# Two layers of attention and routed experts on one core: the first norm on one activation table, finer routing steps, slots on GpSimd, 1/std on VectorE

## The chip, the cores and the metric

The kernel runs on one core of a Trainium2 chip. The metric is the device time of one execution in microseconds (us), the median of several runs. A core has five engines that run their own instruction queues in order: TensorE (matmuls, PE in the profile, with its weight loads as PEld), VectorE (DVE), ScalarE (ACT), GpSimd (POOL) and SyncE (SP, which issues DMAs). They meet only through semaphores.

## The reference, cut to what matters

x is [16, 512, 128] in float32. Each of two layers computes `x = x + attention(xn) * silu(ffn(xn))`, where `xn` is the layer norm of x.

```
layer 0: softmax(q k^T / sqrt(128)) v per block of 512 tokens, one head
         ffn: logits = xn @ gate_w + b; e = the larger index of the top two; 2 * (gelu(xn @ w1[e] + b1[e]) @ w2[e] + b2[e])
layer 1: linear attention with 16 heads of 8: softplus of normalised q and k
         ffn: softmax router, top 1; gate * (relu(xn @ W1[e] + b1[e]) @ W2[e] + b2[e])
```

## The kernel before

**Blocks, units, tiles.** There are 16 blocks of 512 tokens (NB), the batches of the reference; `K` = 4 tiles of 128 tokens each. The norm stage works in units of two blocks (NU = 8) and bodies of two units (NJ = 4). Every product in half precision is three matmuls of high and low float16 halves (`product`, L1141 to L1143); so each intermediate needs a high half (a ScalarE Copy) and a low half (a VectorE subtraction).

**Norm stage** (`norm_stage`, once in each queue). VectorE: `statistics` and `variance` of the next pair of units, then `halves` (float16 halves of the normalised rows) with `rstd` between them. ScalarE: `normalised` (one Identity for each 128 rows), `inv_std` of the next pair (Ln, Exp and Square of 16 values: a first value of 1/std that `rstd` improves by one Newton step), `to_sbuf` (copies the transposes of the pair before out of PSUM). TensorE: `logits` of the pair before, then the transposes (`turn`, L1166). VectorE then adds the bias (`keep_logits`). The last unit is normalised on VectorE. In layer 1 the stage first applies Silu to all eight units of the experts' result (`silu_of`), loads the set with Ln and Exp, and VectorE forms the new x (`finished_x`) ahead of the statistics. In layer 0 nothing chooses the sets: the compiler puts a table load before Ln and one before Exp wherever the active set lacks them.

**Attention of layer 0.** Per block b: T = M x^T (`t_of`, with ScalarE's `t_high` and VectorE's `t_low`), V (`v_of`, `v_high`, `v_low`), and four units q of 128 queries: `scores`, `row_max` (VectorE), `softmax_exp` (ScalarE), transposes of the probabilities (`turn`), their halves, `weigh`, `result`. Unit number u = 4 b + q, 64 in all. VectorE does routing work at chosen units, named in a table:

```
beside = {0: begin, 1: exclude, 3: rest, 4: hot, 7: ranks, 11: totals, 13: starts, 14: expert_tiles,
          16: slots_of_experts, 17: slots_of_tokens, 19: token_slots, 21: tile_experts}
```

**Routing.** `choose` finds each token's expert for one half of the tokens: maximum, mask, first index, exclude, the same again, one-hot. The first half is chosen at the norm's end, the second beside the attention. Two matmuls on the one-hot matrix (`rank_of`, at the end of blocks 1 and 2, in bank 7) give ranks and totals; VectorE copies them out, and `t_of` of blocks 3 and 4 waits for these copies as it uses the same bank. Then come sums over 8 experts x 64 tiles, and at last `pos`, each token's row in the sorted list. When `routed` reaches 3, GpSimd scatters the 64 tiles' rows to DRAM (`scatter`, L411). SyncE waits for all of them and then loads 256 rows at a time, transposed (L316). The experts run over 39 such tiles: TensorE `up`, ScalarE Gelu (L622) or Relu, halves, TensorE `down`, VectorE adds the bias, and GpSimd scatters the result back to the tokens' places. ScalarE's Gelu table is loaded when the attention's last `result` is done. Layer 1 has the same routing in one piece, beside its linear attention.

Of the kernel before, what the change touches and what calls it, by code (L numbers as in the profile page):

```python
# [5 lines left out]
P = 128  # L6
# [6 lines left out]
U32 = mybir.dt.uint32  # L13

# [23 lines left out]
def build(nc, x_d, wq_d, wk_d, wv_d, gate_w, gate_b, ew1, eb1, ew2, eb2, wqkv_d, router_w, router_b,  # L38
# [32 lines left out]
    with ExitStack() as ctx:  # L71
# [3 lines left out]
        def sem(name):  # L75
# [57 lines left out]
        t16 = tv[:, 0:2 * TB].bitcast(F16).rearrange("p (b h n) -> p b h n", b=2, h=2)  # L133
        xnf = tv[:, :].rearrange("p (b k d) -> p b k d", b=2, k=KU)
        v16 = tv[:, 2 * TB:4 * TB].bitcast(F16).rearrange("p (b h k n) -> p b h k n", b=2, h=2, k=K)
# [47 lines left out]
        s_step = sem("s_step")  # L183
        s_out = [sem(f"s_out{p}") for p in range(2)]

        NORM_STEPS = 5
        BESIDE = 3
# [10 lines left out]
                ["silu", "times_att", "added", "under_top", "gate_e"]]  # L198
# [159 lines left out]
        def _(pool):  # L358
# [41 lines left out]

            def scatter(l):

                pool.wait_ge(L[l]["routed"], 3)
# [24 lines left out]
            weights_high(0, ew1, ew2)  # L428
            scatter(0)
# [8 lines left out]
        def _(act):  # L438
            a = nc.scalar

            def norm_stage(l):
# [36 lines left out]
                def body(j):  # L478
# [19 lines left out]
                if l == 1:  # L498
                    act.wait_ge(S["under_top"], 2)
                    a.activation(lg[:], lg[:], ACT.Exp).then_inc(S["gate_e"], 1)  # L500

            def attention():
                S = L[0]

                def t_high(b, p):
                    act.wait_ge(S["t_mm"], b + 1)
                    a.activation(t16[:, p, 0, :], bank[:, 7, :], ACT.Copy).then_inc(S["t_hi"], 1)

                def v_high(b, p):
                    act.wait_ge(S["v_mm"], b + 1)  # L510
                    a.activation(v16[:, p, 0, :, :], bank[:, 7, :].rearrange("p (k d) -> p k d", k=K),
                                 ACT.Copy).then_inc(S["v_hi"], 1)
# [16 lines left out]
                t_high(0, 0)  # L529
                v_high(0, 0)  # L530
# [19 lines left out]
                in_pairs(act, NB, body)  # L550
# [155 lines left out]

# [698 lines left out]
```

## Time and profile before

| | |
|---|---|
| median of 3 runs | 701.03 us (697.51 to 702.61) |
| profiled execution | 700.35 us, span 698.6 us |
| busy TensorE, weight loads | 500.3 us (72%), 408.3 us (58%) |
| busy VectorE | 527.2 us (75%) |
| busy ScalarE | 515.4 us (74%) |
| busy GpSimd | 330.4 us (47%) |

The span is the time from the first to the last instruction; the profiled execution is 1.75 us longer. Roughly, the first norm lasts to 64 us, layer 0's attention to 216, its experts to 340, layer 1's norm to 416, its linear attention to 541, its experts to 665, the final stage to the end. No engine is busy all the time; each stage has its own limit.

### The profile page before, as it was taken

What the parts mean: (1) busy time and instruction counts of PE and PEld (TensorE: products, weight loads), DVE (VectorE), ACT (ScalarE), POOL (GpSimd) and SP (SyncE); (2) the same over time, 40 slices, a digit from 0 to 9 for tenths busy, and PEclk for the clock granted to TensorE, in tenths of its full rate; (3) what the DMA queues carried; (4) which work ended last, traced back from release to release, by engine and by line L of the source; (5) the groups of instructions that cost most, each with busy time, mean ns of one, the idle gap of its engine ahead of it and who ended that gap; (6) DMA issues with size and microseconds to landing.
All of it is one profiled execution on the core that took longest, in us unless ns stands there. A gap on an engine that the chain in (4) does not pass through costs nothing.

```text
span 698.6 us, 18420 instructions
## 1 busy us (share of the span) xinstructions
PE 500.3 (72%) x5427; PEld 408.3 (58%) x5428; DVE 527.2 (75%) x1213; ACT 515.4 (74%) x1163; POOL 330.4 (47%) x338
## 2 busy tenths in 40 slices
PE   1237889999997999999202373777676899999900
PEld 0135567777786888898201351555455788889800
DVE  3866879999994777677379768789988676777728
ACT  3995677888887777677378864789988676767737
POOL 2600000677772767767400410777750276767720
PEclk9975999999999999999855555799999999999965
DMA  7999000133313453433350460222223035433257
GB/s 258 328 247 206 0 2 1 56 107 105 109 65 61 86 88 80 85 80 76 111 194 1 47 75 19 81 83 94 79 83 62 24 76 88 90 78 83 62 192 291
DMA packets 109950, 69.13 MB, mean 99 GB/s; under 512 B 79195, under 2 KB 93601, under 8 KB 109889
## 3 DMA queue, kind: packets, MB, share of 16 engines
q1 hardware_dynamic: 90048, 47.28, 26.7%
q0 software_dynamic: 19840, 21.07, 12.8%
q8 instruction: 33, 0.54, 0.4%
q14 instruction: 29, 0.23, 0.1%
HBM read 30.93 MB, written 33.18 MB: 92 GB/s over the span
## 4 chain that ended last, share of the span: by engine, by line
PE 32%; DVE 25%; ACT 13%; issue 11%; POOL 11%; DMA 4%; SPq 1%; DVEq 1%; ACTq 0%; POOLq 0%
PE bank L1142 11%; PE bank L1141 10%; POOL sorted_rows L411 10%; PE bank L1143 9%; ACT tv L466 3%; ACT slots L475 3%; DVE ss L993 2%; DMA w<-experts_y 2%; ACT pt L622 2%; DVE stats L726 2%; POOL experts_y L422 2%; DVE w L1114 1%; DVE x_sb L1121 1%; DVE pt L972 1%; DVE x_sb L716 1%
## 5 line engine op out<-in xcount | busy, mean ns | idle before, releaser
L422 POOL DMA_INDIRECT experts_y<-prob,ids x156 | 171.3, 1098 | 108.8 <-DVE prob L1084 63.9
L411 POOL DMA_INDIRECT sorted_rows<-xn,pos x128 | 132.8, 1037 | 162.8 <-DVE pos L912 124.4
L622 ACT ACTIVATE pt<-bank,b 128x256 f32<-128x256 f32 x312 | 122.4, 474 | 58.6 <-PE bank L1143 38.4
L1141 PE MATMUL bank<-w,h 128*128 x624 | 121.0, 218 | 5.3 <-DVE h L1078 3.9
L1142 PE MATMUL bank<-w,h 128*128 x624 | 118.4, 218 | 0.1
L1143 PE MATMUL bank<-w,h 128*128 x624 | 118.4, 218 | 0.0
L1141 PE MATMUL bank<-xgt,w 128*128 128x256 f16 x312 | 85.1, 273 | 6.0 <-DVE h L1076 3.7
L1143 PE MATMUL bank<-xgt,w 128*128 128x256 f16 x312 | 85.1, 273 | 0.0
L1142 PE MATMUL bank<-xgt,w 128*128 128x256 f16 x312 | 85.0, 273 | 0.0
L1074 DVE CAST h<-pt 128x512 f16<-128x512 f32 x78 | 35.7, 458 | 50.0 <-ACT pt L622 50.0
L1141 PEld LDWEIGHTS bank<-w,h 128*128 128x128 f16 x624 | 60.3, 97 | 15.5 <-issue 12.4
L1078 DVE TENSOR_TENSOR h<-pt,h 128x512 f16<-128x512 f32 x78 | 54.0, 692 | 15.2 <-ACT h L630 13.6
L1142 PEld LDWEIGHTS bank<-w,h 128*128 128x128 f16 x624 | 60.3, 97 | 6.5 <-issue 0.2
L1166 PE MATMUL bank<-ident,xn 128*128 128x128 f16 x256 | 27.8, 305 | 50.0 <-DVE xn L775 50.0
L1143 PEld LDWEIGHTS bank<-w,h 128*128 128x128 f16 x624 | 60.5, 97 | 0.0
L1076 DVE TENSOR_TENSOR h<-pt,h 128x512 f16<-128x512 f32 x78 | 55.1, 707 | 2.7
L1166 PEld LDWEIGHTS bank<-ident,xn 128*128 128x128 f16 x256 | 25.7, 144 | 50.6 <-DVE xn L775 50.6
L630 ACT ACTIVATE h<-pt 128x512 f16<-128x512 f32 x78 | 49.2, 631 | 4.2
L1141 PE MATMUL bank<-tv,pt 128*128 128x128 f16 x256 | 46.4, 220 | 6.0 <-DVE pt L972 5.3
L972 DVE TENSOR_TENSOR pt<-bank,pt 128x512 f16<-128x512 f32 x64 | 43.7, 683 | 7.6 <-ACT pt L545 6.7
L950 DVE TENSOR_REDUCE nmax<-bank 128x1 f32<-128x512 f32 x64 | 44.0, 687 | 7.0 <-PE bank L1143 5.7
L517 ACT ACTIVATE prob<-bank,nmax 128x512 f32<-128x512 f32 x64 | 43.6, 681 | 5.5 <-DVE nmax L950 5.0
(195 smaller groups left out, 1453.6 us busy)
## 6 DMA issues: line engine op xcount, KB each, us to landing
sorted_rows<-slots SPq DMA_DIRECT2D x2, 5031.0 KB, 36.4
w<-experts_y SPq DMA_DIRECT2D x16, 512.0 KB, 7.0
x_sb<-in_L_attn_x SPq DMA_DIRECT2D x8, 512.0 KB, 6.6
h<-in_L_ffn_w SPq DMA_DIRECT2D x16, 256.0 KB
h<-in_L_ffn_W SPq DMA_DIRECT2D x16, 256.0 KB, 3.0
out<-x_sb SPq DMA_DIRECT2D x16, 256.0 KB, 2.7
experts_y<-prob,ids POOLq DMA_INDIRECT x156
w<-in_L_ffn_w POOLq DMA_DIRECT2D x16, 128.0 KB, 27.4
```

The lines of the kernel that those rows point to most:

```text
L411: g.indirect_dma_start(rows_d[l][:, :], bass.IndirectOffsetOnAxis(pos[:, t:t + 1], 0), xn16[:, t, :], None).then_inc(L[l][f"scat{t % 4}"], 16)
L422: g.indirect_dma_start(y_d[l][:, :], bass.IndirectOffsetOnAxis(ids[:, r, t:t + 1], 0), y_sb[:, s % 4, t, :], None, bounds_check=NT * P - 1 ...
L622: a.activation(h32[:, g, c * TS:c * TS + TS], bank[:, 2 + 2 * (r % 2) + g, c * TS:c * TS + TS], ACT.Gelu if l == 0 else ACT.Relu, bias=b1[ ...
L630: a.activation(h16[:, r % 2, 0, 2:4, :].rearrange("p c n -> p (c n)"), h32[:, 1, :], ACT.Copy).then_inc(S["h_hi"], 1)
L950: v.tensor_reduce(nmax[:, q:q + 1], bank[:, q, :], AX.X, ALU.max, negate=True).then_inc(S["rmax"], 1)
L972: v.tensor_tensor(pt16[:, q % 2, 1, :, :], bank[:, 4 + q % 2, :].rearrange("p (k n) -> p k n", k=K), pt16[:, q % 2, 0, :, :], ALU.subtract ...
L1076: v.tensor_tensor(lo[:, 0, :], h32[:, 0, :], hi[:, 0, :], ALU.subtract).then_inc(S["h_lo"], 1)
L1078: v.tensor_tensor(lo[:, 1, :], h32[:, 1, :], hi[:, 1, :], ALU.subtract).then_inc(S["h_lo"], 1)
L1141: pe.matmul(out, left(0), right(0), start=start, stop=False)
L1142: pe.matmul(out, left(0), right(1), start=False, stop=False)
L1143: return pe.matmul(out, left(1), right(0), start=False, stop=stop)
L1166: m = pe.transpose(dst[:, h, k, :], hl[:, i * K + k, h, :], ident16[:])
```

## The change

- Layer 0's norm: ScalarE asks once, ahead of the norm, for the set that holds both Ln and Exp.
- The T product of block 0 goes into body 2 of the norm, its V product into body 3, in the TensorE, ScalarE and VectorE queues; the scores of units 0 and 1 stand before the logits of the last two norm units. `t16` and `v16` get their own memory.
- Choosing the first half's experts moves behind the norm, between the first row maxima; begin of the second half stands ahead of the attention's body. The steps beside the attention are split finer.
- The copies of ranks and totals out of PSUM go from VectorE to ScalarE.
- The operations that form `pos` in layer 0 go to GpSimd, ahead of its scatter: the reduction over 8 experts becomes three additions of halves and a copy. They start when `expert_tiles` is done (unit 15).
- Layer 1's norm: VectorE forms 1/std itself, from the bits of the variance and three Newton steps (eleven operations in place of three), without ScalarE. ScalarE applies Silu to four units before the norm and to the others inside it; the set with Ln and Exp is loaded after the norm.

```diff
 def slots_of_first_layer():                                   # new, on GpSimd, before scatter(0)
+    pool.wait_ge(L[0]["routed"], 3)
+    g.tensor_tensor(incl, incl, tot, ALU.subtract).then_inc(s_slots, 1)
+    pool.wait_ge(s_slots, 1)
+    g.tensor_tensor(inc_v, inc_v, delta.unsqueeze(2).to_broadcast([P, E, NT]), ALU.add).then_inc(s_slots, 1)
+    pool.wait_ge(s_slots, 2)
+    g.tensor_tensor(tt, te, rank.rearrange("p (t e) -> p t e", e=E), ALU.add).then_inc(s_slots, 1)
+    pool.wait_ge(s_slots, 3)
+    g.tensor_tensor(tt, tt, onehot[:], ALU.mult).then_inc(s_slots, 1)
+    pool.wait_ge(s_slots, 4)
+    g.tensor_tensor(tt[:, :, 0:4], tt[:, :, 0:4], tt[:, :, 4:8], ALU.add).then_inc(s_slots, 1)
+    pool.wait_ge(s_slots, 5)
+    g.tensor_tensor(tt[:, :, 0:2], tt[:, :, 0:2], tt[:, :, 2:4], ALU.add).then_inc(s_slots, 1)
+    pool.wait_ge(s_slots, 6)
+    g.tensor_tensor(tt[:, :, 0:1], tt[:, :, 0:1], tt[:, :, 1:2], ALU.add).then_inc(s_slots, 1)
+    pool.wait_ge(s_slots, 7)
+    g.tensor_copy(pos[:].unsqueeze(2), tt[:, :, 0:1]).then_inc(s_slots, 1)
+    pool.wait_ge(s_slots, 8)
...
 # ScalarE, norm_stage, body(j)
-                    if within(j + 1, NJ):
+                    if l == 0 and within(j + 1, NJ):
                         inv_std(j + 1)
+                    if l == 0 and j == NJ - 2:
+                        t_high(0, 0)
+                    if l == 0 and j == NJ - 1:
+                        v_high(0, 0)
+                    if l == 1 and within(j + 2, NJ):
+                        for p in range(2):
+                            silu_of(2 * j + 4 + p)
                     if within(j - 1, NJ):
                         for p in range(2):
                             to_sbuf(2 * j - 2 + p, p)
...
-                if l == 1:
-                    for u in range(NU):
+                if l == 0:
+                    nc.scalar.preload_act_table_set("natural_log_exp_and_others")
+                    inv_std(0)
+                else:
+                    for u in range(4):
                         silu_of(u)
-                    nc.scalar.preload_act_table_set("natural_log_exp_and_others")
-                inv_std(0)
...
                 if l == 1:
+                    nc.scalar.preload_act_table_set("natural_log_exp_and_others")
                     act.wait_ge(S["under_top"], 2)
...
 # ScalarE, attention, body, between result(u - 2) and softmax_exp(u + 1)
+                        if isinstance(b, int) and b in (2, 3) and q == 0:
+                            counts(b - 1)
...
 # VectorE, norm_stage
+                def rstd_from_bits(j):
+                    v.tensor_scalar(y.bitcast(I32), nw_v[:].bitcast(I32), -0.5, float(RSQRT_SEED + 7 * 2 ** 22),
+                                    ALU.mult, ALU.add).then_inc(S["newton"], 1)
+                    for i in range(NEWTON):
+                        dve.wait_ge(S["newton"], first + 3 * i + 1)
+                        v.tensor_tensor(w, y, y, ALU.mult).then_inc(S["newton"], 1)
+                        dve.wait_ge(S["newton"], first + 3 * i + 2)
+                        v.scalar_tensor_tensor(out=w, in0=w, scalar=-0.5 / D, in1=nw_v[:], op0=ALU.mult, op1=ALU.mult
+                                               ).then_inc(S["newton"], 1)
+                        dve.wait_ge(S["newton"], first + 3 * i + 3)
+                        v.scalar_tensor_tensor(out=y, in0=w, scalar=1.5, in1=y, op0=ALU.add, op1=ALU.mult
+                                               ).then_inc(S["newton"], 1)
...
                         variance(j + 1)
+                        if l == 1:
+                            rstd_from_bits(j + 1)
                     if j == NJ - 1:
                         normalised(NU - 1)
                     halves(2 * j, 0)
-                    if within(j + 1, NJ):
+                    if l == 0 and within(j + 1, NJ):
                         rstd(j + 1)
                     halves(2 * j + 1, 1)
+                    if l == 0 and j == NJ - 2:
+                        t_low(0, 0)
+                    if l == 0 and j == NJ - 1:
+                        v_low(0, 0)
...
 # VectorE, attention
-                t_low(0, 0)
-                v_low(0, 0)
+                begin, exclude, top_mask, rest, hot = choose(0, 0)
+                begin()
+                for u in range(NU - 4, NU - 2):
+                    logits_of(0, u, u % 2)
+                exclude()
+                top_mask()
+                rest()
                 row_max(0, 0)
+                logits_of(0, NU - 2, 0)
                 row_max(1, 1)
+                logits_of(0, NU - 1, 1)
+                hot()
+                begin, exclude, top_mask, rest, hot = choose(0, 1)
+                begin()
+                beside = {0: exclude, 1: top_mask, 3: rest, 5: hot, 13: starts, 14: expert_counts, 15: expert_tiles,
+                          17: tile_marks, 19: tile_experts}
...
 # TensorE, norm_stage
                 def body(j):
+                    if l == 0 and j == NJ - 2:
+                        t_of(0)
+                    if l == 0 and j == NJ - 1:
+                        v_of(0)
                     if within(j - 1, NJ):
...
                 for p in range(2):
+                    if l == 0:
+                        pe.wait_ge(S["xts"], NU - 1)
+                        scores(0, p, p, 0)
                     logits(NU - 2 + p, p)
```

## Rows read from the trace of the kernel before

Times are us from the span's start. In a timeline row the first two numbers are start and duration.

**Rows 1.** Chain of waits in order of time: start, duration, what.

```profile
67.06 0.70 DVE tv L940
...
124.87 1.04 POOL sorted_rows L411
...
214.10 1.29 SPq L316
```

**Rows 2.** Timeline of ScalarE in the first norm.

```profile
12.52 1.28 ACT L455 ACT_TABLE_LOAD   x1
13.81 0.22 ACT L455 ACTIVATE nw_y<-nw_y 128x16 f32<-128x16 f32 x1
...
54.20 3.62 ACT L475 ACTIVATE slots<-bank 128x2048 f16<-128x2048 f16 x2
59.95 3.65 ACT L475 ACTIVATE slots<-bank 128x2048 f16<-128x2048 f16 x2 [2.12 <-PE bank L1166]
```

**Rows 3.** Timeline of VectorE, row maximum of unit 2.

```profile
73.64 0.69 DVE L950 TENSOR_REDUCE nmax<-bank 128x1 f32<-128x512 f32 x1 [1.08 <-PE bank L1143]
```

**Rows 4.** Timeline of ScalarE, t_high of batches 1, 5, 6 and 15.

```profile
73.27 0.59 ACT L507 ACTIVATE tv<-bank 128x512 f16<-128x512 f32 x1
...
115.10 0.59 ACT L507 ACTIVATE tv<-bank 128x512 f16<-128x512 f32 x1
...
123.42 0.60 ACT L507 ACTIVATE tv<-bank 128x512 f16<-128x512 f32 x1
...
200.13 0.59 ACT L507 ACTIVATE tv<-bank 128x512 f16<-128x512 f32 x1
```

**Rows 5.** Windows: length, busy us of PE, PEld, DVE, ACT, POOL, granted clock, DMA.

```profile
56.00:60.00 4.00, 2.88 (x67) 2.79 (x68) 3.83 (x8) 1.88 (x3) 0.00 (x0) 0.88 1.20 244
...
68.00:72.00 4.00, 4.00 (x19) 2.12 (x18) 1.48 (x3) 1.28 (x3) 0.00 (x0) 0.50 0.06 9
160.00:180.00 20.00, 20.00 (x224) 15.89 (x223) 18.77 (x40) 17.32 (x44) 15.73 (x15) 1.00 0.36 111
```

**Rows 6.** Waits of TensorE, 60 to 125 us: total, times, longest.

```profile
PE bank L1141 <- DVE xgt L869: 1.5, 1, 1.5
```

**Rows 7.** Groups by line and shape, VectorE's choosing: busy us, mean ns, idle.

```profile
L827 DVE TENSOR_TENSOR xgt<-xgt,from_last 128x256 f32<-128x256 f32 x4 | 1.7, 426 | 0.1
```

**Rows 8.** Timeline of VectorE, the reduction that ends the routing.

```profile
123.90 0.69 DVE L912 TENSOR_REDUCE pos<-xgt 128x64 uint32<-128x512 f32 x1
```

**Rows 9.** Groups by line and shape on GpSimd.

```profile
L382 POOL TENSOR_SCALAR_AFFINE_SELECT headmask<-headmask 128x128 f32<-128x128 f32 x1 | 0.4, 400 | 0.0
...
L375 POOL TENSOR_SCALAR_AFFINE_SELECT ident<-ident 128x128 f32<-128x128 f32 x1 | 0.3, 293 | 0.2 <-POOL token L372 0.2
...
L384 POOL TENSOR_SCALAR_AFFINE_SELECT headcol<-headcol 128x16 f32<-128x16 f32 x1 | 0.2, 195 | 0.0
```

**Rows 10.** Timeline of ScalarE, from layer 0's attention to its experts.

```profile
216.15 1.28 ACT L633 ACT_TABLE_LOAD   x1
218.75 1.57 ACT L622 ACTIVATE pt<-bank,b 128x256 f32<-128x256 f32 x4 [1.32 <-PE bank L1143]
```

**Rows 11.** Timeline of ScalarE, beginning of the second norm.

```profile
359.22 1.28 ACT L492 ACT_TABLE_LOAD   x1
```

**Rows 12.** Timeline of VectorE in the second norm.

```profile
356.36 0.18 DVE L741 SCALAR_TENSOR_TENSOR nw_v<-mv 128x16 f32<-128x16 f32 x1
361.25 0.17 DVE L748 SCALAR_TENSOR_TENSOR nw_w<-nw_w,nw_v 128x16 f32<-128x16 f32 x1 [4.71 <-ACT nw_w L457]
361.46 0.17 DVE L751 SCALAR_TENSOR_TENSOR nw_y<-nw_w,nw_y 128x16 f32<-128x16 f32 x1
361.67 0.17 DVE L754 SCALAR_TENSOR_TENSOR shift<-nw_a,nw_y 128x16 f32<-128x16 f32 x1
...
387.53 0.23 DVE L796 TENSOR_TENSOR lg<-bank,rbias 128x64 f32<-128x64 f32 x1 [1.54 <-PE bank L1143]
```

More of the change, by code:

```diff
@@ L439, in _, with t_high, v_high @@
             a = nc.scalar
+            def t_high(b, p):
+                act.wait_ge(L[0]["t_mm"], b + 1)
+                a.activation(t16[:, p, 0, :], bank[:, 7, :], ACT.Copy).then_inc(L[0]["t_hi"], 1)
+            def v_high(b, p):
+                act.wait_ge(L[0]["v_mm"], b + 1)
+                a.activation(v16[:, p, 0, :, :], bank[:, 7, :].rearrange("p (k d) -> p k d", k=K),
+                             ACT.Copy).then_inc(L[0]["v_hi"], 1)
             def norm_stage(l):
@@ L527, in result, with counts @@
                                  scale=rden[:, q:q + 1]).then_inc(S["att"], 1)
-                t_high(0, 0)
-                v_high(0, 0)
+                def counts(n):
+                    act.wait_ge(S["rank"], n)
+                    if n == 1:
+                        a.activation(scratch[:, 2 * NT * E:3 * NT * E], bank[:, 7, :], ACT.Copy).then_inc(S["routed"], 1)
+                    else:
+                        a.activation(scratch[:, 0:NT * E].rearrange("p (e t) -> p t e", e=E),
+                                     bank[:, 7, :].rearrange("p (t e) -> p t e", e=E), ACT.Copy).then_inc(S["routed"], 1)
                 softmax_exp(0, 0)
@@ L549, in body @@
                             v_high(b + 1, 1 - p)
-                in_pairs(act, NB, body)
+                in_pairs(act, NB, body, peeled=2)
                 result(NB - 1, NT - 2, 2)
@@ L801, in norm_stage, with logits_of @@
                 variance(0)
-                rstd(0)
+                (rstd, rstd_from_bits)[l](0)
                 for j in range(NJ):
                     body(j)
-                for part in choose(l, 0):
-                    part()
-                for u in range(NU - 4, NU):
-                    keep_logits(u, u % 2)
+                if l == 1:
+                    for part in choose(l, 0):
+                        part()
+                    for u in range(NU - 4, NU):
+                        keep_logits(u, u % 2)
+            def logits_of(l, u, p):
+                S = L[l]
+                dve.wait_ge(S["logits"], u + 1)
+                v.tensor_tensor(unit(lg, u), bank[:, 4 + p, 0:KU * E].rearrange("p (k e) -> p k e", k=KU),
+                                rbias[:, l, :].unsqueeze(1).to_broadcast([P, KU, E]), ALU.add).then_inc(S["lg"], 1)
             def choose(l, half):
@@ L845, in begin @@
                     dve.wait_ge(S["lg"], NU // 2 * (half + 1))
-                    top(chosen)
+                    top_mask()
+                    first_of(chosen)
                 def rest():
-                    top(second[:])
+                    first_of(second[:])
                 if l == 0:
-                    return begin, exclude, rest, hot
+                    return begin, exclude, top_mask, rest, hot
                 return begin, hot
@@ L1153, in _, with t_of, v_of, scores @@
             pe.transpose(bank[:, 7, 0:2 * E * C], b1_rows[:], ident32[0:2 * E * C, 0:2 * E * C]).then_inc(s_prep_mm, 1)
+            def t_of(b):
+                past(pe, L[0]["v_lo"], b)
+                if isinstance(b, int) and b in (3, 4):
+                    pe.wait_ge(L[0]["routed"], b - 2)
+                x = xnt(0, b)
+                product(bank[:, 7, :], lambda h: m16[:, h, :], lambda h: x[:, h, :]).then_inc(L[0]["t_mm"], 1)
+            def v_of(b):
+                pe.wait_ge(L[0]["t_lo"], b + 1)
+                x = xnt(0, b)
+                for k in range(K):
+                    m = product(bank[:, 7, k * D:k * D + D], lambda h: x[:, h, k * P:k * P + P],
+                                lambda h: wv16[:, h, :])
+                m.then_inc(L[0]["v_mm"], 1)
+            def scores(b, u, q, p):
+                pe.wait_ge(L[0]["t_lo"], b + 1)
+                past(pe, L[0]["expd"], u - 3)
+                x = xnt(0, b)
+                product(bank[:, q, :], lambda h: t16[:, p, h, q * P:q * P + P],
+                        lambda h: x[:, h, :]).then_inc(L[0]["score"], 1)
             def norm_stage(l):
@@ L1248, in rank_of @@
                               ).then_inc(S["rank"], 1)
-                t_of(0)
-                v_of(0)
-                scores(0, 0, 0, 0)
-                scores(0, 1, 1, 0)
+                pe.wait_ge(S["xts"], NU)
+                pe.wait_ge(S["lg"], NU)
                 def body(b, j, p):
```

123 lines of the change are left out of this document (54 added, 69 removed).

## The prediction

> **What bounds the kernel now.** I read the chain of waits first, in order of time. It names three stretches that this change touches. In the first norm it runs over ScalarE and then, after the norm, through a row of short hand-overs (TensorE product, ScalarE high half, VectorE low half) that begins the attention. From the attention it goes to VectorE's routing, and from the last routing step to GpSimd's 64 scatters and SyncE's first transposing load [rows 1]. So layer 0's experts start when the scatter has ended, not when the attention has. But the attention is only a step behind: ScalarE loads the Gelu table at 216.15, right after the last attention result, and the first Gelu starts at 218.75 [rows 10]. A gain in the scatter alone would be worth 218.75 - 217.43 = 1.3 us; both must move.
>
> What bounds the attention was read from ScalarE's operation that opens each batch (t_high) [rows 4]. From batch 6 on a batch takes (200.13 - 123.42) / 9 = 8.52 us, with TensorE busy for 20.00 of 20 us at full clock [rows 5]: TensorE is the bound and nothing of this change touches it. The five batches before it take 50.15 us, 7.5 more than 5 x 8.52: there VectorE carries the routing beside its own work. The experts, layer 1's linear attention (which outlasts its scatter) and the final stage are untouched; they start earlier or later as a whole.
>
> **First norm.** Three of four pairs of units pay two table loads, the first pays one that is exposed (its other one lies before the data arrive): 7 x 1.28 = 9.0 us of ScalarE time go [rows 2]. Not all of it shortens the norm. I walked the three queues with the durations of before. VectorE is then late for the second pair (it still has the small weights to prepare), so ScalarE idles about 2 us there; ScalarE's copies of pair 1 come 6.1 us earlier. Then batch 0's V product enters TensorE's queue behind the transposes of units 4 and 5, and ScalarE's v_high waits for it ahead of its own copies of units 4 and 5: about 2.7 us of waiting plus 0.6 of work. These copies started at 54.20 and took 3.6 us [rows 2]; they now end at 55.2 instead of 57.8, and with them the norm: gain 2.6 us. Bounds: 0 (the inserted waits eat all) and 6.1.
>
> **Batch 0 inside the norm.** Before, after the last copy (59.95 + 3.65) come the logits, t, t high, t low (67.06), v, v high, v low, and only then the row maxima and unit 0; VectorE takes up the body with the row maximum of unit 2 at 73.64 [rows 1, 3]. After, t and v of batch 0 are done in the norm, the first scores follow the transposes, and choosing the first half's experts fills VectorE's waits. With the order of the new queues: scores 0 at 59.2, unit 1's row maximum at 62.1, then hot and begin (0.6 + 1.8 us, ten operations of the size of [rows 7]; begin was inside the body before), unit 2's row maximum at 64.9: VectorE is 8.7 us earlier. This holds with TensorE at full clock from about 58. The rows show that it was near full at 56 to 60 and at half at 68 to 72, after it had stood idle for the choosing [rows 5]. After, its work from 56 on is nearly without gaps. If it runs at half for about 8 us all the same, it does 4 us less work, of which VectorE's own lag covers 0.6: 3.4 us less gain. I stand nearer to full: 1.0 us less.
>
> **The routing in the attention.** Removed from VectorE inside the body: begin (1.8), both copies of the counts, which go to ScalarE, the three slot operations and the sum, of which the last alone is 0.69 [rows 8]. Left are steps of about 0.9 us each, with 8.52 us of TensorE to hide in per batch. TensorE's wait for the copied counts (1.5 us [rows 6], one in each of two batches) stays, since ScalarE's copy stands right behind the same matmul; ScalarE has 2.7 us of slack in 20 [rows 5], so the copies cost nothing else. Of the 7.5 us I keep 2 x 1.5 for these waits and 1.4 for batches 1 and 4, where the steps of one batch exceed the slack: 3.1 us gained. Bounds 1.5 and 4.5.
>
> Attention side: 8.7 - 1.0 + 3.1 = 10.8 earlier. End of the table load, and with it the first Gelu on this side: 217.43 - 10.8 = 206.6.
>
> **The slots on GpSimd.** The step that starts them (expert_tiles at unit 15) ends about where batch 4's t_high stands plus four operations of 0.2: 115.10 + 0.7 = 115.8 on the old time axis, 105.0 on the new (10.8 earlier). Before, it was the reduction at 123.90 that started the scatter at 124.87 [rows 1, 8]. No row shows a two-input tensor operation on GpSimd. The nearest are one-input ones [rows 9]: 0.29 us for 128 elements, 0.20 for 16, so 0.18 fixed and 0.87 ns per element; the heaviest pattern 0.40. Lower bound, 0.87 ns also for two inputs: 4 operations of 512 elements at 0.63, then 0.40, 0.29, 0.24, 0.24, with 7 hand-overs at 0.16: 4.8 us. Upper bound, four times that per element: 11.4. I take two inputs at twice the one-input price (4 x 1.08 + 0.63 + 0.40 + 0.29 + 0.29 + 1.1 = 7.0), since it is nearest to rows. VectorE's own price for the same work is 0.69 each [rows 8], but what counts here is the engine that has nothing to do before the scatter. Scatter start: 105.0 + 0.15 + 7.0 + 0.4 = 112.5, 12.3 earlier. Its pace is not changed (64 issues, the rest of the way to the first Gelu 218.75 - 124.87 = 93.9). Scatter side: 206.4. The two sides end within 0.2 us of each other, and the attention is the later one by my sum: the first Gelu comes 12.1 us earlier.
>
> The Trainium skill (GPSIMD Engine Reference, Performance versus the Vector engine) speaks against the move: elementwise work belongs on VectorE, GpSimd takes 4497 ns for a two-input add of 2048 elements where VectorE takes 2293. As an estimate from that page the chain would be about 7.8 us, and the scatter side 207.2; no row of before tests it. The skill also prices a switch of table sets at 2.66 us, 1.38 of it a drain (ScalarE: Activation LUTs, What ACT_TABLE_LOAD costs). Seven loads would then be 18.6 us. The trace does not show that drain: the load at 12.52 lasts 1.28 us and the next operation starts 0.01 later [rows 2], so the sum goes by 9.0.
>
> **Second norm.** Before, 1/std of the first pair waits for ScalarE's eight Silus and a table load at 359.22 [rows 11]: the variance is there at 356.36, VectorE goes on at 361.25 [rows 12]. After, VectorE does eleven dependent operations of 0.21 us itself: the last starts at 358.6, instead of 361.67, 3.1 us earlier. The load moves behind the norm, into a wait of 3.5 us, and costs nothing. Each of the three later pairs costs VectorE eight more operations, 3 x 1.6 = 4.9 us, if nothing covers them. What covers them is that VectorE waits 1.54 us for the logits in a pair [rows 12], because ScalarE's copies come late: ScalarE waited for the variance there, which it no longer has to. Walked through, the last copy comes 2.3 us earlier. Bounds: 3.1 and -1.8.
>
> **Sum.** 12.1 + 2.3 = 14.4 of the profiled execution's 700.35 us (its span is 698.6, with 1.75 around it): 686.0. The median of the runs is 701.03, 0.7 above that execution: 686.7 us.
>
> **The rivals.**
> A. GpSimd's chain is dear and the scatter sets the start of the experts. At the upper bound the scatter side moves from 206.4 to 210.8, the gain falls to 8.0 + 2.3: 690.7. With TensorE at half clock too: 693. For it: nothing in the profile bounds the chain from above. Against: the two sides leave it no slack, but the excess must be over 0.2 us to show and over 4 to matter.
> B. The first norm ends no earlier, as ScalarE waits in its queue for V, and TensorE starts the attention at half clock: 686.7 + 2.6 + 2.4 = 691.7. For it: the old norm shows TensorE at half in its second part. Against: TensorE has more to do there than before.
> C. VectorE becomes the bound of the second norm and the added operations show in full: 2.3 becomes -1.8, 690.8.
> D. Slower: the slots on GpSimd take so long that the scatter ends later than before. First Gelu on that side is 199.4 + chain. From a chain of 19.3 us layer 0 gains nothing, from 21.6 the kernel nothing, and at 29 us (10 ns per element, over ten times the row's) it stands 9.6 - 2.3 = 7.3 above the median, at 708. For it: one operation reads expert-major data in tile-major order, a strided pattern that no GpSimd row has. Against: the dearest pattern that has a row costs 0.40 us instead of 0.29 [rows 9].
> E. It doesn't do what it says: a function outside the loaded set brings loads back beside the first norm or between Silu and the norm's operations. At 5 to 9 us of ScalarE it leaves 692 to 698. Against: in the trace Identity and Square run after Exp without a load of their own.
>
> **How the numbers follow.** Forecast 0.55 (own range 682 to 690), A 0.18, B 0.12, C 0.06, D 0.04, E 0.05. A change is told from none at about 1%, that is 7 us: faster is below 694.0. Nearly all of the forecast, A, B and C lie there: 0.88; same 0.08 (most of E, the ends of A and C); slower 0.04 (D). The range reaches from 682 (both sides at their better bounds, the second norm at 3.1) to 694.5 (A with half the clock, part of C).
>
> **What would show it.** In the new profile: one table load ahead of the first norm and no other until the Gelu's; the row maximum of unit 2 near 65; t_high of batch 6 near 111.5; the first scatter near 112 with eight GpSimd operations ahead of it that take 5 to 11 us; the first Gelu near 206.5; then layer 1's norm 2.3 us shorter than before, counted from its first Silu. What makes it wrong: a wait between the three queues in the first norm that I ordered wrongly, a scatter whose pace changes when it starts earlier, or operations on GpSimd outside my bounds.

## The result and the profile after

The changed kernel takes 681.58 us (median of 4 runs, 679.89 to 685.21); the kernel before took 701.40 beside it (697.51 to 702.61). The ratio of the runs is 0.9734, 95% interval 0.9677 to 0.979. That is faster, by 18.7 us on the 701.03 of the table: 682.4. The forecast was 686.7, its range 682.0 to 694.5: the ratio gives a time just inside, the plain median lies 0.4 us below the lower end. The profiled execution has a span of 680.9 us, 17.7 less than before. Where they went, read from five marks of both traces:

| stretch | before | after | gain |
|---|---|---|---|
| start to the first Gelu | 218.75 | 203.69 | 15.06 |
| to the first Silu | 127.73 | 128.30 | -0.57 |
| to the start of the last copies of transposes in layer 1's norm | 64.73 | 62.90 | 1.83 |
| to the first Relu (layer 1's attention) | 135.22 | 134.33 | 0.89 |
| the rest | 152.17 | 151.68 | 0.49 |

**First norm.** Timeline of ScalarE after, from the first table load to the norm's last copies. It answers to [rows 2].

```profile
0.81 1.28 ACT L536 ACT_TABLE_LOAD   x1 [0.66 <-PEq L1490]
12.86 0.22 ACT L492 ACTIVATE nw_y<-nw_v 128x16 f32<-128x16 f32 x1 [10.77 <-DVE nw_v L798]
...
49.85 0.60 ACT L477 ACTIVATE v<-bank 128x512 f16<-128x512 f32 x1 [2.11 <-PE bank L1233]
50.34 3.64 ACT L514 ACTIVATE slots<-bank 128x2048 f16<-128x2048 f16 x2
56.60 3.65 ACT L514 ACTIVATE slots<-bank 128x2048 f16<-128x2048 f16 x2 [2.62 <-PE bank L1279]
```

One load, at 0.81, ahead of the data, and none between it and the copies: the first Ln stands at 12.86, its Exp follows at 13.11. The copies that stood at 54.20 and 59.95 stand at 50.34 and 56.60, 3.9 and 3.35 us earlier, far from the 9.0 us of loads removed. The row at 49.85 says where some of that stayed: ScalarE waits 2.11 us for V, in its queue ahead of its own copies.

**Into the attention.** VectorE's row maximum of unit 2, behind the last of three steps of choosing that now stand ahead of it (answers to [rows 3]).

```profile
63.74 0.42 DVE L919 TENSOR_REDUCE expert<-xgt 128x32 f32<-128x256 f32 x1
64.19 0.69 DVE L1031 TENSOR_REDUCE nmax<-bank 128x1 f32<-128x512 f32 x1
```

ScalarE's t_high of batches 1, 5, 6, 7 and 15 after (answers to [rows 4]).

```profile
62.84 0.60 ACT L473 ACTIVATE t<-bank 128x512 f16<-128x512 f32 x1 [0.26 <-PE bank L1233]
...
101.73 0.59 ACT L473 ACTIVATE t<-bank 128x512 f16<-128x512 f32 x1
...
110.42 0.60 ACT L473 ACTIVATE t<-bank 128x512 f16<-128x512 f32 x1
...
118.79 0.60 ACT L473 ACTIVATE t<-bank 128x512 f16<-128x512 f32 x1
...
186.39 0.60 ACT L473 ACTIVATE t<-bank 128x512 f16<-128x512 f32 x1
```

The five batches from 62.84 take 47.58 us instead of 50.15. Batch 6 takes 8.37 us instead of 9.22; here is its end in the kernel before, t_high of batch 7:

```profile
132.64 0.59 ACT L507 ACTIVATE tv<-bank 128x512 f16<-128x512 f32 x1
```

From batch 7 on a batch takes the same in both: (200.13 - 132.64) / 8 = 8.44 before and (186.39 - 118.79) / 8 = 8.45 after. Windows after, in the columns of [rows 5].

```profile
56.00:60.00 4.00, 3.74 (x40) 2.81 (x38) 1.72 (x5) 3.40 (x2) 0.00 (x0) 0.57 1.22 265
60.00:64.00 4.00, 3.62 (x54) 2.40 (x51) 3.51 (x10) 2.48 (x7) 0.00 (x0) 1.00 1.24 242
...
160.00:180.00 20.00, 20.00 (x209) 15.48 (x208) 18.74 (x38) 17.26 (x43) 15.73 (x15) 1.00 0.33 98
```

TensorE is granted its full clock (2.4 GHz) from 60 us on, after a stretch in which it was 3.74 of 4 us busy; before, it stood at half (1.2 GHz) from 60 to 72 [rows 5], and in 60 to 64 it was busy for only 1.94 of 4 us. Its two waits for copied counts, now behind ScalarE (waits of TensorE, 60 to 112 us: total, times, longest; answers to [rows 6]):

```profile
PE bank L1231 <- ACT xgt L574: 1.3, 1, 1.3
PE bank L1231 <- ACT xgt L572: 0.9, 1, 0.9
```

**The slots.** Timeline of GpSimd after, all that it does ahead of the scatter. Before, it only waited here.

```profile
102.45 1.27 POOL L412 TENSOR_TENSOR xgt<-xgt 128x512 f32<-128x512 f32 x1 [72.01 <-DVE small L982]
103.80 1.04 POOL L414 TENSOR_TENSOR xgt<-xgt,small 128x512 f32<-128x512 f32 x1
104.92 1.52 POOL L416 TENSOR_TENSOR xgt<-xgt 128x512 f32<-128x512 f32 x1
106.52 1.29 POOL L418 TENSOR_TENSOR xgt<-xgt,onehot 128x512 f32<-128x512 f32 x1
107.89 0.73 POOL L420 TENSOR_TENSOR xgt<-xgt 128x256 f32<-128x256 f32 x1
108.69 0.40 POOL L422 TENSOR_TENSOR xgt<-xgt 128x128 f32<-128x128 f32 x1
109.17 0.31 POOL L424 TENSOR_TENSOR xgt<-xgt 128x64 f32<-128x64 f32 x1
109.54 0.29 POOL L426 CAST pos<-xgt 128x64 uint32<-128x64 f32 x1
110.50 1.07 POOL L440 DMA_INDIRECT sorted_rows<-xn,pos  x1 [0.67 <-POOL pos L426]
```

From 102.45 to 109.83 the chain takes 7.4 us; the scatter starts 14.4 us earlier than in [rows 1]. The chain of waits no longer visits it: in it stand TensorE's products, ScalarE's hand-overs and, at the end, the table load (start, duration, what).

```profile
201.09 0.22 PE bank L1231
...
202.60 0.97 ACT L681
```

So the attention side ends last, but by little: the first product of the experts starts at 202.66, in time for a Gelu at 203.69 that needs the table just then (timeline of ScalarE; answers to [rows 10]).

```profile
202.40 1.28 ACT L681 ACT_TABLE_LOAD   x1
203.69 1.57 ACT L670 ACTIVATE pt<-bank,b 128x256 f32<-128x256 f32 x4
```

The wait of 1.32 us that stood before the first Gelu is gone.

**Second norm.** Timeline of VectorE, first pair (answers to [rows 12]).

```profile
341.86 0.18 DVE L798 SCALAR_TENSOR_TENSOR nw_v<-mv 128x16 f32<-128x16 f32 x1
...
344.17 0.17 DVE L833 SCALAR_TENSOR_TENSOR shift<-nw_a,nw_y 128x16 f32<-128x16 f32 x1
```

From the variance to `shift` 2.31 us, where it was 5.31. Behind that, VectorE has one gap above 0.15 us until 391 (1.21 us ahead of 389.19), and ScalarE waits for VectorE 4.0 us in two waits. The table load is at 398.55, between copies that end at 398.5 and work that starts at 401.99 [rows 11].

### The profile page after: what moved, and what is told of

The parts are those of the page before. It is cut to its first block, busy times and chain, and to the rows that moved or that the text cites. A ratio compares the mean times of both kernels' runs of the same rounds, so it can differ in the third digit from the quotient of the medians.

```text
span 680.9 us, 18417 instructions
## 1 busy us (share of the span) xinstructions
PE 497.0 (73%) x5427; PEld 408.2 (60%) x5428; DVE 527.2 (77%) x1238; ACT 505.8 (74%) x1146; POOL 336.4 (49%) x346
## 4 chain that ended last, share of the span: by engine, by line
PE 44%; DVE 25%; ACT 15%; issue 9%; DMA 2%; POOL 1%; DVEq 1%; SPq 1%; ACTq 1%; POOLq 0%
PE bank L1232 13%; PE bank L1231 13%; PE bank L1233 11%; ACT slots L514 3%; PE bank L1328 3%; ACT tv L505 3%; ACT pt L670 3%; DVE ss L1083 2%; DVE stats L783 2%; DVE h L1168 2%; ACT h L678 2%; POOL experts_y L451 1%; DVE w L1204 1%; DVE x_sb L1211 1%; DMA w<-experts_y 1%
## 5 line engine op out<-in xcount | busy, mean ns | idle before, releaser
L505 ACT ACTIVATE tv<-x_sb,shift,nw_y 128x128 f32<-128x128 f32 x112 | 44.2, 481 | 13.1 <-DVE shift L833 6.8
L1231 PE MATMUL bank<-v,pt 128*128 128x128 f16 x256 | 46.4, 220 | 3.6 <-DVE pt L1062 2.8
```

Source lines behind the costliest of these rows:

```text
L505: a.activation(xnf[:, p, k, :], x[:, k, :], ACT.Identity, scale=nw_y[:, j % 2, n:n + 1], bias=shift[:, j % 2, n:n + 1]).then_inc(S["xn"], 1)
L1231: pe.matmul(out, left(0), right(0), start=start, stop=False)
```

## The experiments

All ratios are to runs of the kernel before on the same chip, with 95% intervals.

**1. The table alone (x1_table_only).** The kernel before with one line moved out of the branch for layer 1, so that layer 0's norm asks for the set too.

```diff
                     for u in range(NU):
                         silu_of(u)
-                    nc.scalar.preload_act_table_set("natural_log_exp_and_others")
+                nc.scalar.preload_act_table_set("natural_log_exp_and_others")
                 inv_std(0)
```

> The kernel before with one line moved: layer 0's norm asks for the set with Ln and Exp, nothing else changes. Theory (the walk through the three queues): without the V copy in ScalarE's queue the last copies of the norm start 6.1 us earlier than 59.95, at about 54, and everything after them moves by that: about 695 us. Rival 1: all seven loads count, 9.0 us, copies at 51, 692. Rival 2: VectorE and TensorE set the norm's end anyway, copies at 57 or later, 698 to 701.

Measured: 693.35 us, ratio 0.9881 (0.9834 to 0.9928). Timeline of ScalarE: the last copies, and the first Gelu.

```profile
46.72 3.62 ACT L475 ACTIVATE slots<-bank 128x2048 f16<-128x2048 f16 x2
52.97 3.65 ACT L475 ACTIVATE slots<-bank 128x2048 f16<-128x2048 f16 x2 [2.62 <-PE bank L1166]
...
211.62 0.84 ACT L622 ACTIVATE pt<-bank,b 128x256 f32<-128x256 f32 x2 [2.48 <-PE bank L1143]
```

The copies come 7.0 us earlier and the first Gelu 7.1. One line is worth about half of layer 0's gain; and its norm ends 3.6 us before that of the full change. Between these two marks the gain was larger. Here are VectorE's row maximum of unit 2, and the window in which TensorE stood at half clock before, in the columns of [rows 5]:

```profile
65.25 0.69 DVE L950 TENSOR_REDUCE nmax<-bank 128x1 f32<-128x512 f32 x1 [0.60 <-PE bank L1143]
```

```profile
68.00:72.00 4.00, 3.52 (x41) 2.71 (x38) 3.83 (x11) 2.42 (x7) 0.00 (x0) 1.00 0.01 1
```

The row maximum comes 8.4 us earlier, 1.4 more than the copies. TensorE is at full clock from 56 to 72 here, so part of this line's gain may be the clock; no run separates the two. The Gelu's table load starts at 207.85, 8.3 us earlier. Of this, 1.2 are lost again in the wait of 2.48 us for the experts' first product, which needs the scattered rows.

**2. The second norm alone (x2_norm2_only).** The kernel before with layer 1's parts of the change: `rstd_from_bits`, Silu inside the norm, the load behind it.

> The kernel before with the second norm's part of the change alone: 1/std on VectorE, four Silus ahead and four inside. Theory: the first pair starts 3.1 us earlier, the added small operations take back about 1, the norm is 1.8 to 2.3 us shorter from its first Silu to its last copies: 699. Rival (VectorE is the bound, the additions show in full): 1.8 us longer, 703. The first norm and the attention keep their times to 0.3 us.

Measured: 696.49 us, ratio 0.9947 (0.9924 to 0.9971). From the first Silu to the last copies 62.89 us against 64.73: a gain of 1.84, as in the full change (1.83). The rest of its 3.8 us is not the norm's (see the clock, below). The stages ahead did not keep their times to 0.3 us: the attention did (table load 0.25 later), but the first Gelu stands at 219.61, 0.86 later, as it waits for its product.

**3. The slots on VectorE (x3_slots_dve).** The changed kernel, `slots_of_first_layer` undone, the old steps at units 16 to 18.

```diff
-            slots_of_first_layer()
+                beside = {..., 15: expert_tiles, 16: slots_of_experts, 17: slots_of_tokens, 18: token_slots,
+                          20: tile_marks, 21: tile_experts}
```

> The changed kernel with layer 0's slots back on VectorE, two operations after unit 16, one after 17, two after 18. Theory: the scatter starts about 1.5 us later than at 110.5, since VectorE does the five operations between its units, and the attention ends 1.5 to 2.5 us later, since 3.8 us of VectorE work fall into three units: 2 us more, 683.5. Rival: GpSimd was worth nothing, VectorE hides the operations and, being faster per operation, starts the scatter no later: no difference, 681.5.

Measured: 685.84 us, ratio 0.9791 (0.974 to 0.9841). Its norm came out 0.55 us earlier than the changed kernel's by the row maximum of unit 2; counted from there the scatter starts 1.1 us later and the first Gelu (205.26) 2.1 later. The move to GpSimd is worth about 2 us, and not for the scatter's start mainly: without it t_high of batch 6 is at 112.07 instead of 110.42, since VectorE carries the five operations itself (3.8 us). The medians are too near to each other to show it.

**4. A longer chain on GpSimd (x4_long_chain).** The changed kernel with four more operations of 512 elements ahead of the scatter; nothing uses their results.

```diff
+                for i in range(4):
+                    g.tensor_tensor(incl, incl, incl, ALU.subtract).then_inc(s_slots, 1)
+                    pool.wait_ge(s_slots, 9 + i)
```

> The changed kernel with four more operations of 512 elements on GpSimd ahead of the scatter (their result is not used), 5.2 us of them. Theory: scatter and attention end within 0.3 us of each other, so nearly all of it shows: first transposing load and first Gelu 5 us later than at 199.07 and 203.69, total 686.5. Rival: the attention hides part of the chain: first Gelu 0 to 3 us later.

Measured: 686.93 us, ratio 0.981 (0.9775 to 0.9845). Timeline of GpSimd.

```profile
109.65 4.39 POOL L429 TENSOR_TENSOR xgt<-xgt 128x512 f32<-128x512 f32 x4
114.33 1.08 POOL L443 DMA_INDIRECT sorted_rows<-xn,pos  x1 [0.29 <-POOL xgt L429]
```

ScalarE at the end of layer 0's attention:

```profile
202.52 1.28 ACT L684 ACT_TABLE_LOAD   x1
208.20 0.84 ACT L673 ACTIVATE pt<-bank,b 128x256 f32<-128x256 f32 x2 [4.40 <-PE bank L1236]
```

The attention ends where it did (table load at 202.52), but the scatter starts 3.8 us later and the Gelu 4.5, at 208.20, after a wait of 4.40. The chain has next to no slack: what is added to it shows at the Gelu. Rival A's mechanism is real; only its price was not paid.

**5 and 6. Where V stands in the norm (x5_vhigh_late, x9_v_early).** In the first, ScalarE's `v_high(0, 0)` goes behind the copies of units 4 and 5; in the second TensorE's `v_of(0)` goes ahead of their transposes.

```diff
 # x5, ScalarE                          # x9, TensorE
-    if l == 0 and j == NJ - 1:         -    if l == 0 and j == NJ - 1:
-        v_high(0, 0)                   -        v_of(0)
     ... to_sbuf(...)                        ... transposes of body j
+    if l == 0 and j == NJ - 1:         +    if l == 0 and j == NJ - 2:
+        v_high(0, 0)                   +        v_of(0)
```

> The changed kernel with ScalarE's v_high of batch 0 behind its copies of norm units 4 and 5 instead of ahead of them. Theory (v_high waits 2.1 us for the V product and holds the copies up): the copies of units 4 and 5 start 2.4 us earlier than at 50.34 and those of 6 and 7 about 2 us earlier than at 56.60; scatter and first Gelu follow by 2: 679.5. Rival: TensorE's transposes or the logits set the last copies; then they stay within 0.5 us of 56.60 and the time at 681.5.

> The changed kernel with TensorE's V product of batch 0 ahead of the transposes of norm units 4 and 5 instead of behind them. Theory: v_high no longer waits, the transposes come 1.2 us later, the copies of units 4 and 5 start about 1.5 to 2 us earlier than at 50.34, and first Gelu and scatter by as much: 680. Rival: the later transposes take back what the wait gave, no difference.

Measured: 678.56 us, ratio 0.9696 (0.9652 to 0.974), and 681.64 us, 0.9745 (0.9692 to 0.9797). ScalarE with the late v high:

```profile
47.42 3.62 ACT L514 ACTIVATE slots<-bank 128x2048 f16<-128x2048 f16 x2
50.93 0.59 ACT L477 ACTIVATE v<-bank 128x512 f16<-128x512 f32 x1
52.80 3.65 ACT L514 ACTIVATE slots<-bank 128x2048 f16<-128x2048 f16 x2 [1.28 <-PE bank L1279]
```

No wait stands ahead of v high any more, copies 3.8 us earlier, first Gelu 3.4 earlier (200.30). With V early the first Gelu comes 2.7 earlier (201.03), but the medians do not show it (681.64 us, expected 680). The wait in ScalarE's queue that the prediction named is confirmed, and it costs about 3.4 us at the first Gelu, more than the 2 us expected.

**7. Counts copied by VectorE (x6_counts_dve).** The changed kernel, the two copies back on VectorE at units 7 and 11.

> The changed kernel with the copies of ranks and totals on VectorE again, at units 7 and 11. Theory: TensorE waits for them 1.2 and 1.5 us instead of 0.9 and 1.3, batches 2 and 3 take 0.3 us more each, everything else is covered: first Gelu 0.5 us later. Rival (VectorE is the bound of these batches): 1.0 to 1.7 us later.

Measured: 683.83 us, ratio 0.977 (0.9723 to 0.9817). TensorE waits 1.2 and 1.5 us for the copies, against 0.9 and 1.3; batches 1 to 5 take 48.3 us against 47.6. So the move of the copies is worth at most 0.7 us here, of which 0.16 lie in batch 1, where TensorE still ran at 0.57 (64 to 68 us). The first Gelu is at 205.99, but 1.6 of its 2.3 us were there by the row maximum of unit 2: TensorE ran at 0.50 in 60 to 64 us, where it ran at 1.00 in the changed kernel.

**8. Two Newton steps (x7_newton2).** `NEWTON = 2`: layer 1's 1/std is computed less exactly, with three operations fewer per pair.

> The changed kernel with two Newton steps instead of three in the second norm, so its 1/std is less exact. Three operations less per pair, 12 in all, 0.21 us each. Theory (VectorE sets the pace of the second norm, it has no idle time from the first Silu to its last half): from first Silu to last copies 2.0 to 2.5 us shorter than 62.9. Rival (ScalarE sets the pace once VectorE is relieved, it is busy for 85 to 90% there): 0.6 to 1 us shorter, only the first pair's.

Measured: 679.55 us, ratio 0.9733 (0.9673 to 0.9793). First Silu to last copies 61.01 us against 62.90: 1.9 of the 4 x 3 x 0.21 = 2.5 us removed. In the changed second norm three quarters of what VectorE is spared show at the end, a little less than the 2.0 to 2.5 expected.

**9 and 10. Batch 0 behind the norm, and the changed kernel again (x8_batch0_outside, after_again).** The first puts T, V and the scores of batch 0 behind the norm in all three queues (on VectorE the row maxima of units 0 and 1 then follow the choosing), and leaves the rest of the change.

```diff
 # in the bodies of the norm, each queue
-                    if l == 0 and j == NJ - 2:
-                        t_high(0, 0)            # t_low, t_of likewise
-                    if l == 0 and j == NJ - 1:
-                        v_high(0, 0)            # v_low, v_of likewise
...
+                t_high(0, 0)                    # behind the norm
+                v_high(0, 0)
```

> The changed kernel with batch 0's T and V products, their halves and the first scores behind the norm again, the choosing as it is. Theory (what the norm gains without the V product ahead of its copies is nearly what the hand-overs behind it cost): the last copies start at 53 instead of 56.6, the row maximum of unit 2 at 65.3 instead of 64.2, first Gelu 1 us later, total 682.5. Rival, as the prediction had it: the hand-overs cost far more than the copies gain, first Gelu 4 us later or more.

> The changed kernel as it is, for a comparison in the same runs. Both theories: 681.6 within 1.5 us, first Gelu within 0.7 us of 203.69.

Measured: 685.2 us, ratio 0.9783 (0.9737 to 0.983), and 683.82 us, 0.9759 (0.9729 to 0.9788). ScalarE in the first:

```profile
52.88 3.65 ACT L514 ACTIVATE slots<-bank 128x2048 f16<-128x2048 f16 x2 [2.62 <-PE bank L1275]
58.72 0.60 ACT L473 ACTIVATE t<-bank 128x512 f16<-128x512 f32 x1 [2.19 <-PE bank L1229]
61.59 0.60 ACT L477 ACTIVATE v<-bank 128x512 f16<-128x512 f32 x1 [2.28 <-PE bank L1229]
...
73.36 0.60 ACT L473 ACTIVATE t<-bank 128x512 f16<-128x512 f32 x1
```

Its norm ends at 52.88 + 3.65, 3.7 us earlier than the changed kernel's; then it waits 2.19 and 2.28 for T and V, and its batch 2 starts at 73.36 against 72.41. VectorE's row maximum of unit 2 stands 0.8 us later than in the changed kernel (64.19):

```profile
65.01 0.69 DVE L1025 TENSOR_REDUCE nmax<-bank 128x1 f32<-128x512 f32 x1 [0.60 <-PE bank L1229]
```

The first Gelu is at 204.56, against 203.69 and 204.05 in the two profiles of the changed kernel: having batch 0 inside the norm is worth only 0.5 to 0.9 us as it was placed, as this experiment's theory had it. TensorE had the better clock without it (1.00 in 56 to 60, against 0.57); how much of the small gain that explains is not shown. That splits layer 0's 15.06 at the first Gelu: the table 7.1 (218.75 to 211.62), the routing in finer steps with the counts on ScalarE and the slots on GpSimd 7.1 (to 204.56), batch 0 inside 0.9. At the start of the table load, where the attention side ends, the same three are 8.3, 4.6 (207.85 to 203.27) and 0.9. Of the 4.6, experiments 3 and 7 give 2.1 to the slots and up to 0.7 to the counts; what is left (choosing moved, finer steps, own memory for T and V) was not taken apart.

**11. All at once (y_all).** The late v high, `rank_of` ahead of `weigh` on TensorE and the copy of the counts ahead of `result` on ScalarE, the Gelu table loaded before the last two results, and two of GpSimd's slot operations started before `expert_tiles`.

> The changed kernel with v_high behind the copies, and three edits more: the rank matmul ahead of the weighing of its unit and ScalarE's copy of it ahead of that unit's result; GpSimd's first two slot operations start when the counts are known and only the addition of delta waits for it; the Gelu table is loaded ahead of the attention's last two results. Theory: 3.4 us from v_high, 1.5 to 2 from TensorE's waits of 0.9 and 1.3 us for the copies, 0.5 to 0.7 from the table, and the scatter side follows since its chain is 2.7 us shorter behind delta: first Gelu at 198 or a little before, total 676. Rival: the copies ahead of the results hold the attention up, or the scatter side does not follow: first Gelu at 200.3 as with v_high alone, total 678.5.

Measured: 679.31 us, ratio 0.9686 (0.9653 to 0.9719), no better than the late v high alone; the first Gelu is at 202.24, where 198 was expected. t_high of batches 1 and 5 stand 37.9 us apart (38.9 with the late v high alone), but that of batch 6 comes 11.65 us after batch 5 (8.69). Three views show where part of it went: GpSimd,

```profile
96.13 1.27 POOL L414 TENSOR_TENSOR xgt<-xgt 128x512 f32<-128x512 f32 x1 [65.81 <-DVE smalli L980]
97.47 1.52 POOL L416 TENSOR_TENSOR xgt<-xgt 128x512 f32<-128x512 f32 x1
```

VectorE beside it,

```profile
97.54 1.49 DVE L990 TENSOR_TENSOR_SCAN small<-small 128x8 f32<-128x8 f32 x1
```

and TensorE, which waited for the work behind it.

```profile
101.34 0.23 PE L1241 MATMUL bank<-v,pt 128*128 128x128 f16 x1 [1.93 <-DVE pt L1072]
```

A scan of eight elements, 0.17 us in the changed kernel, took 1.49, until GpSimd's operation had ended. That is 1.3 us; TensorE's waits for `pt` came to 2.1 us in 93 to 110, where experiment 5 has 0.8. That this is the whole of the 3.0 us is not shown.

**12. A repeat (z_order).** This run was meant to carry the change of order alone, but the kernel that ran had none of it: it is line for line that of experiment 5. Its expectation is therefore not tested, and the order stays open; the run counts as five more of the late v high.

> The kernel with ScalarE's v high of block 0 behind the copies of units 4 and 5, and with the last run's change of order alone: rank_of stands ahead of weigh in TensorE's queue and the copy of the counts ahead of result stays, but result follows softmax_exp. My theory of the kernel with all four changes: the reordering helped (its t_high of batches 1 to 5 took 37.9 us, against 38.9 with the late v high alone), while starting two of GpSimd's slot operations early hurt, because they then ran beside VectorE's step of eight elements, which took 1.49 us instead of 0.17, and t_high of batch 6 came 11.65 us after that of batch 5 instead of 8.69. Expected here: t_high of batch 1 to 5 about 38 us, of batch 5 to 6 8.7 us, the first Gelu at 199.5 (1 us before the one with the late v high alone), about 677.7 us, ratio 0.9685. Rival: the reordering is noise or delays the softmax chain, and the Gelu table loaded early was the help; then the first Gelu stays at 200.3 or later, 678.7 us.

Measured: 678.47 us, ratio 0.9684 (0.9657 to 0.9711). First Gelu at 200.38, against 200.30 in experiment 5. The fastest version, with experiment 11 beside it (0.9686), is thus the changed kernel with v high behind the copies: 0.9684 and 0.9696, against 0.9734 and 0.9759 as changed.

**What the clock does to all of them.** From the last copies of layer 1's norm to the first Relu the changed kernel and its variants have the same code (in the kernel before, the table load stands ahead of the copies), but it took 136.39 us in the repeat, 134.70 in experiment 5 (the same kernel), 135.22 before, 134.33 after, 132.36 in experiment 2 and 131.01 in experiment 4. Windows of the repeat, then of experiment 4 (columns as in [rows 5]).

```profile
490.00:500.00 10.00, 7.48 (x50) 5.44 (x49) 8.40 (x24) 8.24 (x20) 6.87 (x8) 0.96 0.25 79
...
520.00:530.00 10.00, 9.09 (x52) 7.94 (x52) 4.06 (x12) 3.99 (x8) 0.00 (x0) 0.66 0.08 14
```

```profile
490.00:500.00 10.00, 6.67 (x44) 4.38 (x43) 9.12 (x27) 9.27 (x24) 7.87 (x8) 1.00 0.27 79
...
520.00:530.00 10.00, 6.67 (x51) 5.97 (x52) 6.98 (x21) 7.14 (x14) 0.00 (x0) 1.00 0.26 43
```

The repeat has stretches below full clock, experiment 4 none from 440 to 530. Over the whole stage the granted clock is 0.84 in the repeat, 0.85 in experiment 5 and before, 0.86 after, 0.88 in experiment 2 and 0.89 in experiment 4: the higher the clock, the shorter the stage. That this is the whole of the 5 us is likely, not shown. It is why marks inside the trace, and not the totals, carry the parts above.

## Why the prediction came out as it did

**Case and sign.** The forecast's case came: faster, on the attention side, with the scatter just hidden. It was too small by 3.3 us in the profiled sum (14.4 against 17.7), more than its own range (682 to 690) allowed for the plain median. No rival's time came.

**First norm, gain 2.6.** Measured 3.35. The mechanism, ScalarE waiting for V ahead of its copies, was right: 2.11 of the 2.7 us taken, and experiment 5 takes it away. The table alone without V: 7.0 measured, 6.1 in the walk.

**Row maximum of unit 2 at 64.9, 8.7 earlier.** 64.19, 9.45 earlier: just the norm's excess. The 1.0 us taken off for the clock was not due; TensorE was at full clock from 60. The other profiles differ here: in experiment 7's kernel it ran at half in the same window and the mark came 1.6 later, so the allowance was a fair one and only its size for this run was wrong. Where the 9.45 came from is another matter. The table alone, with batch 0 behind the norm, brings this mark to 65.25 (experiment 1); with the choosing and the rest of the change it is 65.01 (experiment 9), and with batch 0 inside 64.19. So 8.4 of the 9.45 are the table's, with what the clock gave back in it, and batch 0 inside adds 0.8. The prediction counted 8.7 - 2.6 = 6.1 us beyond the norm's end under batch 0 and the choosing; against the table alone they are worth 1.1.

**Routing in the attention, 3.1.** Measured from this mark to the table load: 13.75 - 9.45 = 4.3, inside the bounds. This is the largest miss of a term, and its place was wrong too: the five batches gave 2.6, less than the 3.1, batch 6 gave 0.85, and 1.0 lies between the mark and batch 1's t_high. The prediction had "from batch 6 on" untouched at 8.52 us; before, batch 6 still carried routing (9.22 us), and only from batch 7 on the 8.44 of TensorE alone hold. "This wait stays" was a part of it: TensorE's waits for the counts went from 1.2 and 1.5 to 0.9 and 1.3 us, and experiment 7 gives the copies' move 0.7 us.

**Attention side, first Gelu -12.1.** Measured -15.06: 0.75 (norm) + 1.0 (clock) + 1.2 (routing) = 2.95 of the 2.96 missing.

**The slots, 7.0 us.** 7.4 measured. Two errors nearly cancel: the elements were priced too low (4.3 us taken for the four operations of 512, 5.1 measured; 0.63 for 256, 0.73 measured), the hand-overs too dear (0.16 taken, 0.08 measured). The scatter started at 110.50 rather than 112.5, since the routing in front of it was done 2.55 us earlier than I had it. Experiment 4 shows that the statement on which rival A stood, two sides without slack, was right. The estimate from the Trainium skill (GPSIMD Engine Reference, Performance versus the Vector engine), 7.8 us, is also within half a us of the trace. Its advice to keep elementwise work on VectorE did not hold here: experiment 3, on VectorE, is 2 us worse at the Gelu; VectorE was short of time there and GpSimd was not.

**Experts of layer 0, 0.** They took 0.57 us more, not foreseen; its cause stays open.

**Second norm, 2.3.** 1.83, by two kernels. The first pair did what was said (3.0 us saved). The step that was too kind is "what covers them is that VectorE waits": VectorE has only one gap of 1.21 us left there, and in experiment 8 three quarters of the operations left out show. Rival C's mechanism works in the later pairs, at a part of its price.

**Untouched stages.** Taken as moving "as a whole". 0.89 + 0.49 us of the profiled gain came from them; with the spread of 1.7 us between two profiles of one kernel, that says nothing of the change.

**Loads.** The drain that the Trainium skill adds to a table load (ScalarE: Activation LUTs, What ACT_TABLE_LOAD costs) is not seen: seven loads less brought the norm's last copies 7.0 us earlier in experiment 1; by the page's price they would be 18.6, by the rows 9.0.

## What to carry to other kernels

Before work of the next stage goes into a queue, ask what stands behind it there: batch 0's products inside the norm gave at most 0.9 us, because ScalarE waited for V ahead of its own copies, and one line moved gave 3.4 more. When two sides of a join end within 0.2 us of each other, sizing both matters more than which engine is "meant" for the work. And a forecast of a mark can come near for a sum of parts that were never taken singly: here the mark behind the norm moved by 9.45 us, and one line, the table, moved it by 8.4.

## What the runs showed of the hardware

- **A VectorE operation with two inputs in SBUF took longer beside a GpSimd operation.** `tile_marks` (320 elements) took 0.48 us in layer 1 before and 1.40 in layer 0 after, beside GpSimd's third operation (104.92 to 106.44): timeline of VectorE after, and of experiment 3, where GpSimd has no such operation,

```profile
105.39 1.40 DVE L1002 TENSOR_TENSOR work<-tile_no,small 128x320 f32<-128x320 f32 x1
...
113.96 0.48 DVE L1016 TENSOR_TENSOR work<-tile_no,small 128x320 f32<-128x320 f32 x1
```

VectorE's subtractions for `pt`, with one input in PSUM, kept their 0.67 us beside the same chain. The scan of experiment 11 ended at 99.03, as GpSimd's operation ended at 98.99. The Trainium skill (SBUF — State Buffer, Who interferes with whom) has this as a rule: a VectorE instruction with two SBUF inputs contends with a GpSimd instruction that reads SBUF. Both rows agree with it, and it is a cost of moving work to GpSimd that my sum had left out; here 0.9 us of VectorE, of which at most 0.25 shows (this batch took 8.69 us, the later ones 8.45).
- **Price of two-input operations on GpSimd**, float32, 128 partitions: 1.04 us with a broadcast operand, 1.27 contiguous, 1.52 with a strided operand for 512 elements; 0.73, 0.40, 0.31 for 256, 128, 64; 0.08 between dependent ones. The 1.27 is not fixed: in experiment 4 four contiguous ones that read and write one buffer took 4.39 together, 1.04 each. VectorE takes 0.69 for 512 and 1.05 for the strided one in experiment 3.
